# A routed feed-forward stage on eight cores: results gathered back in two shares of the tokens instead of scattered

## The chip, the cores and the metric

One Trainium2 chip, all eight NeuronCores, one launch. Two batches of four layer stages are computed; four cores share a batch. The stage that is changed, the routed experts of layer 0, is computed in full by every core for its batch, so no core waits for another inside it. The metric is the device time of the slowest core, in microseconds. Cores 0 to 3 are one die, cores 4 to 7 the other.

## The reference

Four residual blocks follow each other on 2048 tokens of width 128. Each adds the layer norm of a sublayer of the layer norm of x. The changed stage is the second one:

```python
logits = flat @ router_w.T                      # 8 experts
probs = jax.nn.softmax(logits)
topk_p, topk_i = jax.lax.top_k(probs, 2)
topk_w = topk_p / topk_p.sum(-1, keepdims=True)
for e in range(E):
    out = out + _mlp(flat, w_fc[e], w_proj[e]) * combine[:, e:e + 1]
out = out + _mlp(flat, shared_fc, shared_proj)  # _mlp: relu(x @ w_fc.T)^2 @ w_proj.T, width 512
```

So each token needs two of eight experts, and a shared one that all tokens pass.

## The kernel before

**Tokens and tiles.** The 2048 tokens are 16 chunks of 128 (four groups of four chunks, in the code `t` or `g`). Their 4096 choices are sorted by expert into tiles of 128 slots. Each expert fills up its last tile with free slots, so up to 39 tiles (`TILES`) are made for any routing. The number of a tile's expert is only known on the chip: `tile_offset` holds the offset of its weights, and PE, DVE and ACT load it into a register.

**Finding the order.** DVE picks the two experts of each token (`pick`), counts places with matrix products on PE, and has for each choice a position (tile and column). It then builds one-hot tables, `column_hot` (which column), `tile_hot` and `tile_choice` (which tile, times the token's number), in L904 to L914. 32 matmuls (`choices`, L761) multiply them, and DVE turns the result into `source` (the token row that a slot gathers; row 0, which is no token's, for a free slot) and `target` (where its result goes), L918 to L922. After that DVE computes the gates.

**The loop over the tiles.** POOL gathers a tile's 128 token rows from the DRAM tensor `token_rows` by an indirect DMA (`gather`, L1056), at first 16 tiles ahead (`LEAD`), and makes with each tile or pair of tiles one of the 32 gate diagonals (`diagonal`, L1053). PE transposes up to four gathered tiles in one go (`turn_in`, L782, six steps ahead of the first of them, `AHEAD`), DVE copies them out (L951). For a tile, PE makes four fc matmuls (`tile_fc`, L803) into one of four banks (`Z`), DVE rectifies (L962), ACT squares (L1031), and three steps later (`BEHIND`) PE makes the four projection matmuls (`tile_project`, L814). ACT also copies the next tile's fc weights (L1036). DVE copies two projected tiles at a time (L974, `RETURNS`) into one of 16 places of `y_sb`, and POOL scatters each tile with an indirect DMA to the DRAM tensor `back` (L1074), whose rows are in the order of the tokens.

**After the loop.** SyncE waits for all scatters and reads `back` with four transfers of 512 KB, one for each group (L714). PE adds, for each chunk, its two results times the two gate diagonals onto the shared expert's result (L845), and the group is normalized, added to x and normalized again for the next stage, group by group in an interleaved order (`in_turn`: moments L244 and L247, rstd on ACT L252, scaling L260 on DVE and L274 on ACT; POOL adds for the first three groups, DVE for the last, L986). The four groups' shared expert is computed on PE with `fc(g)` (L207 to L209) and `project(g)` (L737): groups 0 to 3's fc and groups 0, 1 and half of 2's projection stand ahead of the loop, the rest behind it. The next stage begins on PE at L1165, behind a barrier (L158) of the core's engines.

## Time and profile before

| | us |
|---|---|
| median of 3 runs | 469.71 |
| lowest, highest | 464.98, 471.34 |
| the profiled execution | 462.12 |
| its span on the slowest core (3) | 460.3 |
| PE, DVE, ACT, POOL busy on core 3 | 343.7, 264.3, 240.2, 182.2 |

The experts' stage lies at about 60 to 239 us of the span of core 3, the two stages of layer 1 behind it. In the profile's 40 slices (11.5 us each) POOL is busy nine tenths only in slices 9 to 16, which are the loop; the GB/s are about 40 there and reach 147 in slice 19, where SyncE reads the results. A share of busy time over the whole span says little here, as each stage has another limit. All times in what follows are microseconds from the start of the span of the core that is named.

### The profile page before, as it was taken

Reading aid. Unit: us, or ns where it says so; the run is one execution under the profiler, and the core shown is the slowest. Engines: PE = TensorE matmul, PEld = TensorE weight load, DVE = VectorE, ACT = ScalarE, POOL = GpSimd, SP = SyncE. Lnnn points to the kernel's source line nnn. Section 1 sums busy time; section 2 is a strip of 40 time slices with the busy share of each in tenths; the row PEclk is TensorE's granted clock in tenths of the full one; section 3 lists DMA queues with packets and bytes.
Section 4 is the critical chain, followed back from the end, with each engine's and each line's share of the span. In section 5 each row is a group of like instructions: output and inputs, shape, how many; then the busy total and the mean of one; then the engine's idle time right before and its main releaser. Section 6 shows DMA issues by size and latency. Waiting matters only on the chain. (4 is left out here: it accounts for less than half of the span.)

```text
span 460.3 us, 7386 instructions; the slowest of 8 cores (449.8 to 460.3 us)
## 1 busy us (share of the span) xinstructions
PE 343.7 (75%) x2398; PEld 293.2 (64%) x2398; DVE 264.3 (57%) x717; ACT 240.2 (52%) x588; POOL 182.2 (40%) x194
## 2 busy tenths in 40 slices
PE   0997489959767767996629482978699759798973
PEld 0696377859666756994526382756598547577852
DVE  5388937125223234420667966899855348977535
ACT  4634626846334345310558313778576537779652
POOL 0322221885888887550212950447700004440000
PEclk9999559999988999998759795999889979999998
DMA  6596020121111116015107030011100000110000
GB/s 158 76 295 246 1 76 17 46 41 31 40 41 46 42 41 41 36 41 147 49 6 280 0 115 1 1 43 27 36 1 1 0 0 14 46 35 2 1 0 23
DMA packets 14313, 24.68 MB, mean 54 GB/s; under 512 B 4131, under 2 KB 10276, under 8 KB 13636
## 3 DMA queue, kind: packets, MB, share of 16 engines
q1 hardware_dynamic: 11636, 19.03, 14.3%
q0 software_dynamic: 2496, 5.12, 5.3%
q8 instruction: 20, 0.33, 0.3%
q14 instruction: 17, 0.14, 0.1%
q10 hardware_dynamic: 144, 0.07, 0.1%
HBM read 18.11 MB, written 3.87 MB: 48 GB/s over the span
## 5 line engine op out<-in xcount | busy, mean ns | idle before, releaser
L962 DVE TENSOR_SCALAR results<-bank 128x512 f32<-128x512 f32 x39 | 26.7, 690 | 65.6 <-PE bank L803 38.7
L1056 POOL DMA_INDIRECT tiles<-token_rows,source x39 | 39.4, 1010 | 25.9 <-DVE source L920 18.5
L1909 POOL TENSOR_TENSOR pre_cen<-pre_cen,pre_xn 128x320 f32<-128x320 f32 (+2 forms) x16 | 16.0, 1001 | 81.0 <-DVE pre_cen L1732 80.9
L1074 POOL DMA_INDIRECT back<-xn_tokens,target x39 | 38.5, 987 | 22.2 <-DVE xn_tokens L974 13.0
L207 PE MATMUL bank<-hs_hi,wi_hi 128*128 128x320 f32 (+2 forms) x64 | 25.9, 405 | 16.1 <-DVE hs_lo L1717 8.7
L252 ACT ACTIVATE rstd<-moments,eps 128x4 f32<-128x4 f32 (+2 forms) x26 | 7.7, 296 | 46.4 <-DVE moments L247 46.3
L1031 ACT ACTIVATE results<-results 128x512 f32<-128x512 f32 x19 | 12.0, 630 | 35.0 <-DVE results L962 26.0
L207 PEld LDWEIGHTS bank<-hs_hi,wi_hi 128*128 128x128 f32 x64 | 13.4, 209 | 24.6 <-issue 9.5
L1031 ACT ACTIVATE hidden<-results 128x512 f32<-128x512 f32 x20 | 12.5, 626 | 24.8 <-DVE results L962 19.8
L803 PE MATMUL bank<-xt,w_own 128*128 128x128 f32 x168 | 23.9, 284 | 1.1 <-issue 0.9
L814 PE MATMUL bank<-wpj,results 128*128 x152 | 22.7, 296 | 2.4 <-DVE xn_tokens L974 1.2
L814 PE MATMUL bank<-wpj,hidden 128*128 x160 | 23.0, 285 | 1.5 <-issue 1.2
L1629 PE MATMUL bank<-pre_sq,pair_ones 128*128 128x320 f32 (+2 forms) x64 | 23.1, 443 | 0.1
L803 PEld LDWEIGHTS bank<-xt,w_own 128*128 128x128 f32 x168 | 21.7, 199 | 2.0 <-issue 1.7
L814 PEld LDWEIGHTS bank<-wpj,results 128*128 128x128 f32 x152 | 20.1, 205 | 4.2 <-issue 4.2
L1909 POOL TENSOR_TENSOR post_sq<-post_sq,pre_xn 128x320 f32<-128x320 f32 (+2 forms) x16 | 16.8, 1049 | 15.0 <-DVE post_sq L1732 14.7
L782 PE MATMUL bank<-ident,tiles 128*128 128x128 f32 x39 | 6.9, 298 | 21.2 <-DMA tiles<-token_rows,source 17.1
L814 PEld LDWEIGHTS bank<-wpj,hidden 128*128 128x128 f32 x160 | 20.7, 200 | 2.1 <-issue 2.1
L1833 ACT ACTIVATE pre_sq<-bank 128x320 f32<-128x320 f32 (+2 forms) x32 | 13.8, 430 | 15.7 <-PE bank L209 15.7
L1573 PEld LDWEIGHTS bank<-kr,qr 128*128 128x128 f32 x152 | 21.1, 201 | 0.8
L1727 DVE SCALAR_TENSOR_TENSOR pre_xn<-bank,vec,rot 128x320 f32<-128x320 f32 (+2 forms) x32 | 17.6, 551 | 6.3 <-PE bank L209 5.8
L208 PE MATMUL bank<-hs_lo,wi_hi 128*128 128x320 f32 (+2 forms) x64 | 21.2, 332 | 0.0
(343 smaller groups left out, 1069.3 us busy)
## 6 DMA issues: line engine op xcount, KB each, us to landing
raw<-in_wi SPq DMA_DIRECT2D x2, 1280.0 KB, 7.6
w_fc<-in_wfcT SPq DMA_DIRECT2D x1, 2304.0 KB, 17.5
wpj<-in_wpjT SPq DMA_DIRECT2D x1, 2304.0 KB, 22.4
vb<-vt SPq DMA_DIRECT2D x17, 128.0 KB, 3.0
results<-back SPq DMA_DIRECT2D x4, 512.0 KB, 9.5
wl<-in_wl SPq DMA_DIRECT2D x2, 789.0 KB, 23.1
rot<-in_rot SPq DMA_DIRECT2D x1, 1408.0 KB, 11.9
x_tokens<-in_x SPq DMA_DIRECT2D x4, 256.0 KB, 5.5
```

Of the source, the lines that this page charges most:

```text
L207: nc.tensor.matmul(to, w_hi, x_hi, start=True, stop=False)
L208: nc.tensor.matmul(to, w_hi, x_lo, start=False, stop=False)
L803: mm = nc.tensor.matmul(z_bank[i % Z][:, cs], w_tile[i % FETCHED][:, cs], xt[:, n % TURNED, i - TURNS[n].start, :], start=True, stop=True)
L814: mm = nc.tensor.matmul(y_bank[n % 2][:, at * P:(at + 1) * P], hidT[i % HIDDEN][:, j * P:(j + 1) * P], wpj_flat[:, bass.ds(offset + j * P, ...
L962: nc.vector.tensor_scalar(rectified[i % 2], z_bank[i % Z][:, :], 0.0, None, ALU.max).then_inc(S["r"][0], 1)
L1031: nc.scalar.activation(hidT[i % HIDDEN], rectified[i % 2], ACT.Square).then_inc(S["hidT"][0], 1)
L1056: nc.gpsimd.indirect_dma_start(tiles[:, i, :], None, token_rows, bass.IndirectOffsetOnAxis(source[:, i:i + 1], 0)).then_inc(s_tile[TURN_OF ...
L1074: nc.gpsimd.indirect_dma_start(back, bass.IndirectOffsetOnAxis(target[:, i:i + 1], 0), y_sb[:, i % BACK, :], None).then_inc(s_back[i % BAC ...
L1573: mm = nc.tensor.matmul(to[:, m * P:(m + 1) * P], qr[:, m, 2 * c + w, :], kr[:, m, k0:k0 + P], start=False, stop=(m == NM - 1), skip_group ...
L1629: nc.tensor.matmul(bank[b][2][:, 0:width], pair_ones[:, :], sq["pre"][:, b, 0:width], start=True, stop=True).then_inc(S["nrm"][b], 1)
L1727: nc.vector.scalar_tensor_tensor(xn["pre"][:, b, 0:width], bank[b][1][:, 0:width], vec[:, l, s0 + 1:s0 + 2], rot[:, t0 + 1, cols], ALU.mul ...
L1909: nc.gpsimd.tensor_tensor(t3, t3, xn["pre"][:, b, 0:width], ALU.add).then_inc(S["t3"][b], 1)
```

## The change

The tokens are split into two shares, chunks 0 to 11 and chunks 12 to 15 (`EARLY` = 12). Each share is sorted into tiles of its own: 31 for the first and 15 for the second, 46 in all (`TILES_OF`). DVE builds the tables of share 0, turns them into `source`, computes the gates, and then does the same for share 1; the choices no longer count in twos, which saves the shift, and `target` is gone.

POOL scatters nothing. DVE copies four projected tiles at a time, SyncE writes them in the order of the tiles to `made[0]` or `made[1]` (with two buffers, `STORES`), and POOL gathers the results back by `made_at`, a chunk and a choice at a time (`take_back`): 24 gathers when all tiles of share 0 are stored (`stored(0)`), with the last 12 diagonals between them, then 8 when share 1 is stored. They land in the space of the first 32 of `tiles`. A gather of tokens now waits until tile i - 12 has been rectified (`LEAD`).

There are five z banks in place of four, projections run five tiles behind, six `hidT` in place of four, seven weight buffers in place of six; a turn stands five steps ahead, the first four turns hold two tiles each. The shared expert's `fc(3)` and all of `project(2)` move behind the loop, `project(3)` becomes `project_last`. The sums of groups 0 to 2 are each made when their eight gathers have landed, those of the last group chunk by chunk (`last_sum`) in four banks. Groups 0 and 1 are normalized together, group 2 after them, the last one by itself; all additions to x are on DVE. In a step, ACT copies weights before it squares.

```diff
-TILES = (TOP * N + E * (P - 1)) // P
...
+EARLY = CHUNKS - NC
+CHUNKS_OF = [range(0, EARLY), range(EARLY, CHUNKS)]
+SHARES = len(CHUNKS_OF)
+TILES_OF = [(TOP * len(cs) * P + E * (P - 1)) // P for cs in CHUNKS_OF]
+FIRST_OF = [sum(TILES_OF[:part]) for part in range(SHARES)]
+TILES = sum(TILES_OF)
...
-FIRST_TURNS = [2, 2]
+FIRST_TURNS = [2] * 4
...
-RETURNS = ranges([2] * 19 + [1])
-TILE_COLS = TILES + TILES % 2
-LEAD = 4 * BATCH
-BACK = 16
-BEHIND = 3
+BACK = 4
+RETURNS = ranges([min(BACK, count - i) for count in TILES_OF for i in range(0, count, BACK)])
+STORES = 2
+LEAD = 12
+BEHIND = 5
...
-        TURN_STEPS = [max(tiles_of.start - AHEAD, n) for n, tiles_of in enumerate(TURNS[1:])]
+        FETCHED = 7
+        AHEAD, TURNED = 5, 3
+        EARLY_STEPS = [0, 1, 3, 6, 9, 12, 15]
+        TURN_STEPS = EARLY_STEPS + [tiles_of.start - AHEAD for tiles_of in TURNS[1 + len(EARLY_STEPS):]]
...
+        ring = sbe("ring", [P, 10, FF])
...
+        y_sb = xn_tokens[:, CHUNKS - BACK * STORES:CHUNKS, :]
...
+        DIAGONALS = [(1, c) for c in range(EARLY)] + [(0, c) for c in range(KEPT_SUMS * NC)] + LATE_DIAGONALS
...
+        z_bank = fc_bank + [two[3][0], two[0][1], two[2][0]]
...
-                for i in range(BACK):
-                    sp.wait_ge(s_back[i], 16 * len(range(i, TILES, BACK)))
-                for t in range(NG):
-                    sp.dma_start(results[:, t * NC:(t + 1) * NC, :, :],
-                                 back[t * G * TOP:(t + 1) * G * TOP, :].rearrange("(c p k) d -> p c k d", p=P, k=TOP)).then_inc(s_read[t], 16)
+                for n, tiles_of in enumerate(RETURNS):
...
+                    sp.wait_ge(S["y"][0], tiles_of.stop)
+                    sp.dma_start(made[part][rows, :].rearrange("(c p) d -> p c d", p=P), y_sb[:, at:at + len(tiles_of), :]).then_inc(s_made[n % STORES], 16)
...
+                def choices(part, k):
+
+                    pe.wait_ge(S["hot"][0], TOP * part + k + 1)
+                    pe.wait_ge(S["taken"][0], 2 * (TOP * part + k + 1))
...
-                choices(0)
+                choices(0, 0)
                 project(0, range(1, 2))
-                choices(1)
+                choices(0, 1)
                 project(0, range(2, NC))
                 fc(2)
+                for k in range(TOP):
+                    choices(1, k)
                 project(1)
-                fc(3)
-                project(2, range(0, NC // 2))
...
-                project(2, range(NC // 2, NC))
-                project(3)
-
                 pe.wait_ge(S["r"][0], TILES)
+                fc(NG - 1)
...
+                project(2)
...
+                        mm = nc.tensor.matmul(to, diag[k][c], results[:, c, k, :], start=False, stop=(last and k == TOP - 1))
...
+                for t in range(NG - 1):
+                    pe.wait_ge(S["diag"][0], 1 + max(n for n, (k, c) in enumerate(DIAGONALS) if c // NC <= t))
+                    pe.wait_ge(s_back[t], 16 * TOP * NC)
...
+                        mm = weighted(sum_bank[t][:, c * P:(c + 1) * P], t * NC + c, c == NC - 1)
...
+                project_last()
...
+                for c in range(NC):
+                    pe.wait_ge(s_last[c], 16 * TOP)
+                    weighted(last_bank[c][:, 0:P], EARLY + c, True).then_inc(S["last_sum"][0], 1)
...
+                def choice_tables(part, cs):
...
+                def sources(part):
+                    cols = slice(FIRST_OF[part], FIRST_OF[part] + TILES_OF[part])
+                    dve.wait_ge(S["slot_of"][0], part + 1)
+                    step(nc.vector.tensor_reduce(number[:, cols], choice_bank[part][:, 0:2 * TILES_OF[part]].rearrange("p (h i) -> p i h", h=2), AX, ALU.add))
+                    nc.vector.tensor_scalar(source[:, cols], number[:, cols], float(1 - P), 0.0, ALU.add, ALU.max).then_inc(S["pos"][0], 1)
+
+                choice_tables(0, CHUNKS_OF[0])
...
+                choice_tables(1, CHUNKS_OF[1])
...
+                sources(1)
...
                     for n, tiles_of in enumerate(RETURNS):
-                        if step_ == tiles_of.stop + BEHIND:
...
+                            if n >= STORES:
+
+                                dve.wait_ge(s_made[n % STORES], 16 * (n // STORES))
+                            count, at = len(tiles_of), n % STORES * BACK
                             nc.vector.tensor_copy(y_sb[:, at:at + count, :], chunks(y_bank[n % 2][:, :])[:, 0:count, :]).then_inc(S["y"][0], count)
...
+                for ts in (range(0, KEPT_SUMS), range(KEPT_SUMS, NG - 1)):
...
+                add(t)
+                next_moments(dve, S, t)
+                next_dve_scale(dve, S, t)
...
-                rectify_square(3)
...
                         nc.scalar.activation(w_tile[step % FETCHED], w_fc[:, bass.ds(offset, FF)], ACT.Copy).then_inc(S["wt"][0], 1)
...
+                rectify_square(NG - 1)
...
+                def take_back(c, k, done):
...
+                    nc.gpsimd.indirect_dma_start(results[:, c, k, :], None, made[part], bass.IndirectOffsetOnAxis(made_at[:, k, c:c + 1], 0)).then_inc(done, 16)
...
+                def stored(part):
...
+                        pool.wait_ge(s_made[b], 16 * len([n for n in range(b, len(RETURNS), STORES) if part or RETURNS[n].stop <= TILES_OF[0]]))
...
                 pool.wait_ge(S["pos"][0], 1)
...
+                for i in range(TILES):
...
+                        pool.wait_ge(S["pos"][0], 2)
...
+                        pool.wait_ge(S["r"][0], i - LEAD + 1)
                     gather(i)
...
-                    if i % 2:
+                    if i % 2 and i // 2 < TOP * CHUNKS - len(LATE_DIAGONALS):
                         diagonal(i // 2)
-                for i in range(TILES):
-                    if i + LEAD < TILES:
-                        gather(i + LEAD)
-                    if i == 0:
-                        pool.wait_ge(S["pos"][0], 2)
-                        pool.wait_ge(S["hid"][0], NG * NF)
-                    pool.wait_ge(S["y"][0], i + 1)
-                    nc.gpsimd.indirect_dma_start(back, bass.IndirectOffsetOnAxis(target[:, i:i + 1], 0), y_sb[:, i % BACK, :], None
```

The order on POOL from the end of the loop's gathers on. Before, each gather stands with a scatter to `back`; the piece is one of 23 alike, followed by scatters alone:

```order
L1056 DMA tiles<-token_rows,source 128x128
L1074 DMA back<-xn_tokens,target 9088x128
L1053 TENSOR_SCALAR pre_cen<-ident,rs 128x128
L1056 DMA tiles<-token_rows,source 128x128
L1074 DMA back<-xn_tokens,target 9088x128
```

After, from the last gathers of tokens to the first and the last gathers of results (`made`):

```order
L1122 DMA tiles<-token_rows,source 128x128 x6
L1127 DMA tiles<-made,made_at 128x128 x2
L1119 TENSOR_SCALAR tables<-ident,rs 128x128
L1127 DMA tiles<-made,made_at 128x128 x2
L1119 TENSOR_SCALAR tables<-ident,rs 128x128
...
L1119 TENSOR_SCALAR column_hot<-ident,rs 128x128
L1127 DMA tiles<-made,made_at 128x128 x8
```

The 39 scatters are gone from between the gathers, and 32 gathers of results stand behind all gathers of tokens.

The order on PE ahead of the first turn, before: the last of `project(1)`, the first of `fc(3)`'s twelve matmuls of 512 columns, half of `project(2)`, then the turn:

```order
L737 MATMUL bank<-wpj,post_xn 128x128 x2
L207 MATMUL bank<-in_hi,w_hi 128x512
L208 MATMUL bank<-in_lo,w_hi 128x512
...
L209 MATMUL bank<-in_hi,w_lo 128x512
L737 MATMUL bank<-wpj,pre_sq 128x128 x2
L737 MATMUL bank<-wpj,post_sq 128x128 x2
L737 MATMUL bank<-wpj,pre_sq 128x128 x2
L737 MATMUL bank<-wpj,post_sq 128x128 x2
L782 MATMUL bank<-ident,tiles 128x128 x2
```

After, from the choices of share 1 (eight matmuls, ahead of `project(1)`) to the first turn:

```order
L786 MATMUL bank<-tables,column_hot 128x30 x8
L761 MATMUL bank<-wpj,pre_xn 128x128 x2
L761 MATMUL bank<-wpj,post_xn 128x128 x2
...
L761 MATMUL bank<-wpj,pre_xn 128x128 x2
L761 MATMUL bank<-wpj,post_xn 128x128 x2
L808 MATMUL bank<-ident,tiles 128x128 x2
```

`fc(3)` and half of `project(2)` no longer stand between `project(1)` and the turn.

The order on PE behind the last tile's projection, before: the last of `project(3)`, the two copies of `acc`, the first sum:

```order
L737 MATMUL bank<-wpj,pre_xn 128x128 x2
L737 MATMUL bank<-wpj,post_xn 128x128 x2
L838 MATMUL bank<-acc,ident 128x512 x2
L845 MATMUL bank<-results,pre_cen 128x128
L845 MATMUL bank<-results,column_hot 128x128
```

After: the last of `fc(3)`, the copies, `project(2)`, the first sum:

```order
L215 MATMUL bank<-in_hi,w_lo 128x512
L862 MATMUL bank<-acc,ident 128x512 x2
L761 MATMUL bank<-wpj,pre_sq 128x128 x2
...
L761 MATMUL bank<-wpj,post_sq 128x128 x2
L867 MATMUL bank<-tiles,tables 128x128
L867 MATMUL bank<-tiles,column_hot 128x128
```

`fc(3)` now stands behind the loop, and `project(2)` behind the copies.

## Rows read from the trace of the kernel before

**Rows 1.** Cores: span and mean granted clock of TensorE.

```profile
core 6: 459.5 us, clock 0.892
```

**Rows 2.** Windows, core 3: busy us per engine, PEclk, DMA share, GB/s.

```profile
72.75:77.85 5.10, 4.36 (x48) 4.01 (x49) 4.58 (x8) 4.33 (x10) 0.00 (x0) 1.00 0.00 0
112.00:145.00 33.00, 22.60 (x181) 21.66 (x179) 10.60 (x19) 13.52 (x22) 27.92 (x33) 0.95 0.16 43
```

**Rows 3.** Timeline of POOL, core 3: start, us, operation [idle before].

```profile
111.29 1.03 POOL L1056 DMA_INDIRECT tiles<-token_rows,source  x1 [0.17 <-issue]
112.59 1.00 POOL L1074 DMA_INDIRECT back<-xn_tokens,target  x1 [0.27 <-issue]
...
177.15 1.03 POOL L1056 DMA_INDIRECT tiles<-token_rows,source  x1 [0.17 <-issue]
```

**Rows 4.** Timeline of PE, core 3, around two turns.

```profile
120.22 0.66 PE L782 MATMUL bank<-ident,tiles 128*128 128x128 f32 x4 [3.27 <-DMA tiles<-token_rows,source]
121.05 1.15 PE L814 MATMUL bank<-wpj,results 128*128 x8 [0.18 <-issue]
122.04 1.06 PE L803 MATMUL bank<-xt,results 128*128 128x128 f32 x8
...
123.83 1.06 PE L803 MATMUL bank<-xt,w_own 128*128 128x128 f32 x8
...
132.70 1.12 PE L782 MATMUL bank<-ident,tiles 128*128 128x128 f32 x4 [3.92 <-DMA tiles<-token_rows,source]
```

**Rows 5.** Timeline, core 3, from the loop's end to the next stage.

```profile
210.00 2.53 SPq L714 DMA_DIRECT2D results<-back  x4
...
219.33 0.89 DVE L244 BATCH_NORM_STATS2 stat<-bank 128x6 f32<-128x128 f32 x4 [13.49 <-PE bank L845]
...
228.18 1.34 DVE L260 TENSOR_SCALAR xn_tokens<-bank,moments,rstd 128x128 f32<-128x128 f32 x4
...
238.93 1.30 PE L1165 MATMUL bank<-ident,xn_tokens 128*128 128x128 f32 x5 [12.97 <-PEq L158]
```

**Rows 6.** Groups by line, DVE, core 3, 64 to 92 us: busy, mean ns.

```profile
L909 DVE TENSOR_TENSOR column_hot<-column_of,columns_of 128x2048 bf16<-128x2048 bf16 x2 | 2.4, 1220 | 0.0
```

**Rows 7.** Timeline, core 3, around the first tiles.

```profile
79.28 1.15 POOL L1056 DMA_INDIRECT tiles<-token_rows,source  x1 [18.52 <-DVE source L920]
...
86.50 0.48 PE L207 MATMUL bank<-in_hi,w_hi 128*128 128x512 f32 x1
...
91.72 1.01 POOL L1056 DMA_INDIRECT tiles<-token_rows,source  x1 [0.17 <-issue]
91.77 0.38 PE L782 MATMUL bank<-ident,tiles 128*128 128x128 f32 x2
...
93.05 1.13 PE L803 MATMUL bank<-xt,w_own 128*128 128x128 f32 x8 [0.90 <-issue]
...
94.77 1.01 POOL L1056 DMA_INDIRECT tiles<-token_rows,source  x1 [0.17 <-issue]
```

**Rows 8.** The tile tiles, core 6: its transfers.

```profile
DMA to landing us min/median/max: 2.4/2.6/7.1
```

**Rows 9.** DMA issues: bytes of one, median us to landing.

```profile
x_tokens<-in_x SPq DMA_DIRECT2D x4, 256.0 KB, 5.5
...
out<-xw SPq DMA_DIRECT2D x2, 128.0 KB, 1.7
```

**Rows 10.** Timeline of DVE, core 3: what it waits for.

```profile
123.77 0.69 DVE L962 TENSOR_SCALAR results<-bank 128x512 f32<-128x512 f32 x1 [2.17 <-PE bank L803]
...
128.41 0.69 DVE L962 TENSOR_SCALAR results<-bank 128x512 f32<-128x512 f32 x1 [3.62 <-remote]
...
133.14 0.69 DVE L962 TENSOR_SCALAR results<-bank 128x512 f32<-128x512 f32 x1 [2.09 <-remote]
```

**Rows 11.** Timeline, core 6, the same moment.

```profile
123.80 1.06 PE L803 MATMUL bank<-xt,w_own 128*128 128x128 f32 x8
...
124.89 0.69 DVE L962 TENSOR_SCALAR results<-bank 128x512 f32<-128x512 f32 x1 [1.10 <-PE bank L803]
```

More of the change, by code:

```diff
@@ L638, in sandwich_kernel @@
         linear_scope.close()
-        S = sems("moe", row_names("post") + " done " + row_names("next"), NG)
-        S |= sems("moe", "fc relu hid proj acc none sub expd route mask count counted slots totals pos columns hot taken slot_of gates diag sums  xT xt wt first_wt z r hidT yp y offsets", 1)
+        S = sems("moe", row_names("post") + " sums done " + row_names("next"), NG)
+        S |= sems("moe", "fc relu hid proj acc none sub expd route mask count counted slots totals pos columns hot taken slot_of gates made_at diag last_sum xT xt wt first_wt z r hidT yp y offsets", 1)
         s_tile = [nc.alloc_semaphore(f"s_tile{i}") for i in range(len(TURNS))]
-        s_back = [nc.alloc_semaphore(f"s_back{i}") for i in range(BACK)]
+        s_made = [nc.alloc_semaphore(f"s_made{i}") for i in range(STORES)]
         s_rows = nc.alloc_semaphore("s_rows")
-        s_read = [nc.alloc_semaphore(f"s_read{t}") for t in range(NG)]
+        s_back = [nc.alloc_semaphore(f"s_back{t}") for t in range(NG - 1)]
+        s_last = [nc.alloc_semaphore(f"s_last{c}") for c in range(NC)]
         tiles = sbe("tiles", [P, TILES, P])
@@ L692, in sandwich_kernel @@
         once_hot = column_hot[:, :, :, :].rearrange("p n d c -> p (n d c)").bitcast(F32)
[L693 removed]
+        diag = [[tables[:, c, :] for c in range(CHUNKS)], [once_hot[:, c * P:(c + 1) * P] for c in range(CHUNKS)]]
+        KEPT_SUMS = 2
         fc_bank = [two[0][0], two[1][0]]
@@ L925, in _ @@
+                sources(0)
                 dve.wait_ge(S["expd"][0], 2)
@@ L943, in _ @@
                 nc.vector.tensor_copy(w_tile[0], w_fc[:, bass.ds(offset, FF)]).then_inc(S["first_wt"][0], 1)
+                sources(1)
+                for part, cs in enumerate(CHUNKS_OF):
+                    of = slice(cs.start, cs.stop)
+                    nc.vector.tensor_scalar(made_at[:, :, of], positions[:, :, of], float(-(RAISED + FIRST_OF[part]) * P), None, ALU.add).then_inc(S["made_at"][0], 1)
                 def turned_in(n):
@@ L953, in _ @@
                 turned_in(0)
-                for step_ in range(TILES + BEHIND + 1):
+                for step_ in range(TILES + BEHIND):
                     i = step_
```

287 lines of the change are left out of this document (159 added, 128 removed).

## The prediction

> **What bounds the kernel now.** I read the cores first, then the stretches around the experts' loop, then the timelines of POOL and PE. The reader is to see that core 6, on the other die, ends as late as the profiled core 3 [rows 1], and that in 112 to 145 us POOL is busy for 27.9 of 33 us, more than PE, DVE or ACT [rows 2].
>
> POOL sets the pace of the loop. For each tile it issues one gather, one scatter and one diagonal, back to back: a gather starts at 111.29, and the 21st after it at 177.15, which is 65.86 us or 3.14 us a tile [rows 3]. PE turns four tiles at a time, and the turn waits for the last gather: 120.22, then 132.70, so 12.5 us for four tiles, with PE idle for 3.3 and 3.9 us before it [rows 4]. Where no gather is missing, PE needs 1.79 us a tile (one fc at 122.04, the next at 123.83), plus 0.83 us for each turn (120.22 to 121.05), of which I count 0.45 us as its own time, so some 0.11 us a tile: **1.90 us** [rows 4].
>
> After the loop comes a tail with little in it: the four reads are issued at 210.00, the first sum is ready at 219.3, and the next stage starts at 238.9 [rows 5]. From there to the end (221.4 us) nothing is changed.
>
> **The change, part by part.** All sums are in times of core 3.
>
> *Head.* The first gather waits for the choice tables. For share 0 they have 12 of 16 chunks and 31 of 40 columns. The tables take DVE 4.58 us in 72.75 to 77.85 [rows 2], of which column_hot 2.4 [rows 6]; by size this part shrinks to 12/16 and the other 2.2 to 12/16 of 31/40, so to 1.8 and 1.3, 1.5 us less. One small operation goes (0.2), more waits between operations cost some 0.6. First gather 79.3, then **78.2**. On PE fc(3) and half of project(2) stood between 86.5 and the first turn at 91.77 [rows 7]: 5.2 us leave, some 0.7 us of choice matmuls and waits come, and the turn moves to 87.3. DVE has more to do before it (tables of share 1, at 4/16 and 15/40 of the old size 1.0 us and with their small operations about 2.9 us; second sources and made_at 0.8) and by my sum is free at 87.2: hidden, but only just; each us more would show in full. The first tile starts at **88.3** instead of 93.05, 4.7 us earlier.
>
> *Loop.* 46 tiles in place of 39 (31 and 15). POOL has no scatters any more: a gather and half a diagonal, 3.05 us for two gathers (91.72 to 94.77) [rows 7], 1.53 us a tile. PE becomes the bound at 1.90. At the start POOL is behind: tile 23 is gathered at 78.2 + 23 x 1.53 = 113.4, lands 2.6 us later [rows 8] at 116, which is when PE gets to the turn of step 15. From step 19, at 122.7, PE runs alone: 16 steps to step 35 are 30.4 us, 153.1.
>
> Added are waits for free slots. A slot without a token gathers row 0 of token_rows; before there are 39 x 128 - 4096 = 896 of them, after 46 x 128 - 4096 = 1792, 896 in each share, and the last tiles of each share are wholly free. A gather lands after 2.4 to 2.6 us, but up to 7.1 [rows 8]. I read the long ones as the wholly free tiles, with 128 reads of one row each; the trace has no row that shows it. Bounds: nothing, or 3 x 4.5 us in each share. I take 4 us for tiles 28 to 30 and 2.5 us for tile 43, whose turn stands ahead of project(30): twelve tiles of lead hide the rest. Step 35 at **159.6**.
>
> *Stores.* SyncE now writes four tiles at a time. Project(30) ends at 161.4, the copy of up to 0.7 us follows, and the store lands after 1.7 to 5.5 us (the nearest transfers: 128 KB out and 256 KB in) [rows 9]; I take 3. POOL can begin to take back at **165.1**.
>
> *Taking back.* 24 gathers and 12 diagonals for share 0, a pattern like gather, scatter, diagonal, so 3.14 us a chunk: 37.7 us, to 202.8. Then 8 gathers at 1.27 (1.00 and the gap of 0.27 [rows 3]): the last starts at 211.7 and lands 2.6 us later and a little, **214.5**. What PE has to do meanwhile is hidden: fc(45) at about 178.6 and five projections to 187, fc(3) and the two copies of acc about 6, project(2) 3.6, so the sums 0 and 1 at about 199 to 201, the sum 2 when its chunks land at 204.4. Four groups of normalization took 18 to 19 us in a row (219.3 to 238.9) [rows 5]; three of them now run before 212, leaving one.
>
> *Tail.* The last sum 0.5, moments 0.6, rstd 0.6, four scalings on DVE 1.3 [rows 5], the sum with x 0.6 to 1.5, moments 1.2, rstd 0.6, scale 0.9: 6.9 us in the middle, then 1.4 us to the next stage as before. It starts at 214.5 + 6.9 + 0.5 + 1.4 = **223.3** instead of 238.9. That is 15.6 us less of a span of 460.3 (462.1 us for the execution). The median of the runs shown is 469.7, 7.6 us above it; I take the same saving there: **454 us**.
>
> **The rivals.** *PE's ends are seen late.* On core 3 fc(12) ends at 124.89 by its record (123.83 + 1.06), but DVE starts on it at 128.41; its starts at 123.77, 128.41 and (two tiles on) 133.14 make 3.1 us a tile, though PE issued them at 1.79 [rows 4, 10]. On core 6 DVE starts at once (123.80 + 1.06, then 124.89) under the same POOL load [rows 11]. Today this costs nothing, as POOL allows no more than 3.14 us a tile. Five banks, and projections five tiles behind, hide up to some 7 us of it. While POOL takes back without a pause the pace of 3.1 would hold the last 8 tiles of such a core: step 38 at 165, the last end seen at 190, the last y at 197, fc(3), acc and project(2), seen as late, 15 us more, the first sum at 214, and then four groups of normalization in 22 us: next stage at 237 to 239. The slowest core counts, so **466 us** (460 to 472).
>
> *The same, in the whole loop; this is the slower side.* If the pace p is above 1.90 from the first tile, step 35 lies at 88.3 + 35p and the stage ends 65.2 us later, 1.4 of them the barrier. It decides from p = 2.43, where the next stage starts at 238.9; at 2.75 it is 11 us later. Against it: POOL, at one gather a tile, has pauses of a fifth of the time, and without them on core 3 the lateness never grew beyond the 3.1 us that POOL took for a tile. For it: nothing in the trace shows that the pauses are enough. Price: **482 us** at 2.8.
>
> *The gathers back do not overlap.* If each of the 32 waited for the landing of the one before, at 2.6 us [rows 8], they would take 83 us in place of 49, and the time were **488 us**. Against it: the gathers from token_rows start at half that distance [rows 7]. The Trainium skill, "DMA: Bandwidth & Descriptors", section "Rules for kernel authors", says that many small transfers are to be coalesced, as under 64 KB mostly overhead is paid; this change goes the other way, from four reads of 512 KB to 32 gathers of 64 KB. By the fit of its section on one DMA (2.0 us and the bytes at 436 GB/s) 32 in series take 32 x 2.15 = 69 us, an estimate from that page, which would make it 473 us.
>
> *The loop is better than I think*: free slots cost nothing and the store lands in 2 us. Then the start of taking back moves from 165.1 to 157.6, and the time is **446 us**.
>
> *The change does not bring what it says*: with the tail bound by POOL's 32 gathers, the loop could be as fast as it likes. That holds in my own forecast: 165.1 + 37.7 + 10.1 is the chain, and only what comes before project(30) moves it.
>
> **How the numbers follow.** Forecast 454 (447 to 460): 0.50. Better, 442 to 447: 0.13. Late ends in the part of taking back, 460 to 473: 0.24. Slower, above 473: 0.13, of which 0.02 are gathers that do not overlap. The range reaches from the better case to the end of the late one: 444 to 473. Faster by over 2% is below 460.3, about what a measurement of this kernel can tell: 0.61. Within 2%: 0.26. Slower, above 479: with the upper part of the last cases 0.13.
>
> **What would show it.** Right, step by step: first gather near 78, first tile near 88, turns at 7.6 us for four tiles in the middle of the loop with no wait for gathers but at steps 23 and 35; POOL's first gather from made near 165, its last near 212; next stage near 223. The chain of the experts' end on POOL, not on DVE. If DVE still waits for PE's matmuls with long idle times on some cores, and the first sum comes after 210 there, the late ends decide. It is wrong if a turn waits at every fourth tile, if the tables of share 1 hold DVE beyond the first turn, or if a gather from made takes longer than one from token_rows: 0.1 us more on each is 3.2 us.

## The result and the profile after

| | before | changed |
|---|---|---|
| median, us | 468.08 (4 runs) | 479.74 (4 runs) |
| lowest to highest | 464.98 to 471.34 | 476.45 to 480.32 |
| profiled execution | 462.12 | 476.45 |
| its span on core 3 | 460.3 | 474.7 |

The ratio is 1.023, 95% interval 1.014 to 1.033: the change makes the kernel slower; whether by more than 2% is open. (In some executions a die runs some per cent longer at a lower granted clock; the ratios leave those out, the medians hold all executions.) The page and the cores of the changed kernel; the row of core 6 answers to [rows 1]:

```profile
span 474.7 us, 7738 instructions; the slowest of 8 cores (452.1 to 474.7 us)
PE 370.5 (78%) x2517; PEld 320.0 (67%) x2517; DVE 273.8 (58%) x736; ACT 251.1 (53%) x602; POOL 176.9 (37%) x196
```

```profile
core 0: 452.1 us, clock 0.909
core 1: 470.7 us, clock 0.894
core 2: 457.1 us, clock 0.855
core 3: 474.7 us, clock 0.865
core 5: 459.1 us, clock 0.847
core 6: 455.0 us, clock 0.859
```

Cores 1 and 3 are 14 to 23 us longer than cores 0 and 2, which run the same program beside them. Before, they were 1 to 11 us longer. Two things happened at once: no core gained what was forecast, and two lost more than the others. The stretches of the loop, cores 3, 0, 1 and then core 5 (length, busy us of PE, PEld, DVE, ACT, POOL, granted clock, DMA share, GB/s; they answer to [rows 2]):

```profile
130.00:160.00 30.00, 30.00 (x227) 30.00 (x227) 13.65 (x21) 16.31 (x27) 16.90 (x20) 0.81 0.29 57
```

```profile
130.00:160.00 30.00, 30.00 (x271) 30.00 (x271) 14.99 (x24) 18.79 (x32) 19.09 (x22) 1.00 0.51 61
```

```profile
130.00:160.00 30.00, 29.64 (x264) 29.41 (x264) 15.40 (x26) 19.56 (x33) 19.55 (x23) 1.00 0.58 69
```

```profile
130.00:160.00 30.00, 25.30 (x206) 25.08 (x205) 12.25 (x18) 15.02 (x24) 14.05 (x17) 0.89 0.59 58
```

PE is the engine that is busy now, as the change intends. But on core 3 it is granted 0.81 of 2.4 GHz, between the chip's two levels (1.2 and 2.4 GHz), and 227 matmuls fit in 30 us; core 2 has the same. Cores 0 and 1 of the same die are granted 1.00 in the same stretch, and 271 and 264 matmuls fit. On core 5 it waits for a sixth of the time, and the DMA engines are busy for 0.59 of it. The turns on core 5 (against [rows 4]) stand 5.8 to 8.2 us apart, except for two (12.4 and 10.0 us); the first of these waited for a gather:

```profile
124.23 0.60 PE L808 MATMUL bank<-ident,tiles 128*128 128x128 f32 x4
...
136.68 1.12 PE L808 MATMUL bank<-ident,tiles 128*128 128x128 f32 x4 [4.70 <-DMA tiles<-token_rows,source]
```

The same core's last copy of share 0 and POOL's first gather back, 12.45 us after POOL's last gather of tokens:

```profile
164.49 0.56 DVE L1016 COPY xn_tokens<-bank 128x384 f32<-128x384 f32 x1 [0.61 <-PE bank L840]
...
172.83 0.94 POOL L1127 DMA_INDIRECT tiles<-made,made_at  x1 [12.45 <-issue]
```

The copy ends at 165.05, and POOL, which waits for its store, goes on 7.8 us later; the store itself takes 7.0 us from issue to landing.

What is long is the landing of the last gathers of each share, where most of the free slots are, and of those right behind them. In this trace of core 5 tiles 28 to 31 land after 7.2, 9.7, 11.1 and 11.2 us, tiles 32 to 35 after 8 us, tiles 43 to 45 after 7.0 to 10.9, and most others after 2.4 to 3.6. Tile 31 is the first of share 1; its gather stands behind those of the last tiles of share 0, and the turn at 136.68 waits for it.

Last, core 3 from the first gather back to the next stage, the counterpart of [rows 5, 10]:

```profile
181.16 0.94 POOL L1127 DMA_INDIRECT tiles<-made,made_at  x1 [10.31 <-issue]
...
197.02 0.82 PE L829 MATMUL bank<-xt,ring 128*128 128x128 f32 x5 [0.16 <-issue]
...
204.65 0.69 DVE L1006 TENSOR_SCALAR ring<-bank 128x512 f32<-128x512 f32 x1 [3.12 <-remote]
...
226.20 0.94 POOL L1127 DMA_INDIRECT tiles<-made,made_at  x1 [0.27 <-issue]
...
229.56 0.89 DVE L250 BATCH_NORM_STATS2 stat<-bank 128x6 f32<-128x128 f32 x4 [15.19 <-remote]
...
253.75 2.58 PE L1248 MATMUL bank<-ident,xn_tokens 128*128 128x128 f32 x11 [16.93 <-PEq L164]
```

PE's last fc ends at 197.8, and DVE takes it up at 204.65. DVE's last rectifies start 3.1 to 3.8 us apart (187.12, 190.93, 193.98, 197.07, 200.84, 204.65). The first sum is taken up at 229.56, when POOL's last gather is over. Core 2, the same places:

```profile
189.03 1.06 PE L829 MATMUL bank<-xt,ring 128*128 128x128 f32 x8
...
190.12 0.69 DVE L1006 TENSOR_SCALAR ring<-bank 128x512 f32<-128x512 f32 x1 [0.57 <-issue]
...
206.51 0.89 DVE L250 BATCH_NORM_STATS2 stat<-bank 128x6 f32<-128x128 f32 x4 [9.51 <-PE bank L867]
...
235.50 1.73 PE L1248 MATMUL bank<-ident,xn_tokens 128*128 128x128 f32 x7 [8.78 <-PEq L164]
```

There the last fc, which ends at 190.09, is taken up at 190.12, and the first sum at 206.5, 17 us before POOL's last gather (223.4). Core 1 was granted 1.00 in the loop and still began its next stage 15 us after core 2:

```profile
175.75 0.94 POOL L1127 DMA_INDIRECT tiles<-made,made_at  x1 [13.88 <-issue]
...
205.51 0.69 DVE L1006 TENSOR_SCALAR ring<-bank 128x512 f32<-128x512 f32 x1 [4.63 <-remote]
...
250.86 1.51 PE L1248 MATMUL bank<-ident,xn_tokens 128*128 128x128 f32 x6 [13.82 <-PEq L164]
```

Its last fc ends at 196.1 and is taken up 9.4 us later. So the late ends need no low clock.

### The profile page after: what moved, and what is told of

The parts are those of the page before. It is cut to its first block and busy times, and to the rows that moved or that the text cites. A ratio compares the mean times of both kernels' runs of the same rounds, so it can differ in the third digit from the quotient of the medians.

```text
span 474.7 us, 7738 instructions; the slowest of 8 cores (452.1 to 474.7 us)
## 1 busy us (share of the span) xinstructions
PE 370.5 (78%) x2517; PEld 320.0 (67%) x2517; DVE 273.8 (58%) x736; ACT 251.1 (53%) x602; POOL 176.9 (37%) x196
## 5 line engine op out<-in xcount | busy, mean ns | idle before, releaser
L1006 DVE TENSOR_SCALAR ring<-bank 128x512 f32<-128x512 f32 x46 | 31.8, 691 | 61.9 <-PE bank L829 35.4
L840 PE MATMUL bank<-wpj,ring 128*128 x240 | 38.8, 305 | 2.4 <-issue 1.8
L1127 POOL DMA_INDIRECT tiles<-made,made_at x32 | 31.0, 967 | 17.5 <-issue 17.5
L840 PEld LDWEIGHTS bank<-wpj,ring 128*128 128x128 f32 x240 | 34.2, 215 | 4.8 <-issue 4.6
L829 PE MATMUL bank<-xt,ring 128*128 128x128 f32 x200 | 30.7, 305 | 2.0 <-DVE xt L995 1.8
L829 PEld LDWEIGHTS bank<-xt,ring 128*128 128x128 f32 x200 | 28.4, 220 | 2.6 <-DVE xt L995 2.0
L1084 ACT ACTIVATE ring<-w_fc 128x512 f32 x25 | 15.8, 630 | 22.2 <-PE bank L829 15.0
L1090 ACT ACTIVATE ring<-ring 128x512 f32<-128x512 f32 x30 | 18.9, 630 | 13.9 <-DVE ring L1006 9.5
L215 PE MATMUL bank<-hs_hi,wi_lo 128*128 128x320 f32 (+2 forms) x64 | 21.1, 329 | 0.0
L1084 ACT ACTIVATE w_own<-w_fc 128x512 f32 x20 | 12.6, 629 | 16.0 <-PE bank L829 11.6
```

The source lines that it names most:

```text
L215: return nc.tensor.matmul(to, w_lo, x_hi, start=False, stop=True)
L829: mm = nc.tensor.matmul(z_bank[i % Z][:, cs], w_tile[i % FETCHED][:, cs], xt[:, n % TURNED, i - TURNS[n].start, :], start=True, stop=True)
L840: mm = nc.tensor.matmul(y_bank[n % 2][:, at * P:(at + 1) * P], hidT[i % HIDDEN][:, j * P:(j + 1) * P], wpj_flat[:, bass.ds(offset + j * P, ...
L1006: nc.vector.tensor_scalar(rectified[i % 2], z_bank[i % Z][:, :], 0.0, None, ALU.max).then_inc(S["r"][0], 1)
L1084: nc.scalar.activation(w_tile[step % FETCHED], w_fc[:, bass.ds(offset, FF)], ACT.Copy).then_inc(S["wt"][0], 1)
L1127: nc.gpsimd.indirect_dma_start(results[:, c, k, :], None, made[part], bass.IndirectOffsetOnAxis(made_at[:, k, c:c + 1], 0)).then_inc(done, 16)
```

## The experiments

Theory A: on some cores PE's ends come late while POOL issues indirect transfers without a pause. Theory C: a loop in which PE never pauses is granted 0.81. Theory E: free slots, all of which read row 0, make gathers long. The letters between them are rivals, told with the run that they belong to. The first four kernels ran on one chip, once each.

**Results brought back without POOL.** The 32 gathers become plain transfers:

```diff
+                            sp.dma_start(results[:, c, k, :], made[part][n * P:(n + 1) * P, :]).then_inc(s_last[c - EARLY] if part else s_back[c // NC], 16)
...
-                        take_back(c, k, s_back[c // NC])
```

> The changed kernel, but the 32 gathers back are plain transfers of 64 KB by SyncE, of rows in the order of the tiles: the same bytes, other rows, so the sums are of other tokens' results. POOL issues nothing behind the loop but its 12 diagonals. Theory A (PE's ends are seen late on cores 1 and 3 because POOL issues indirect transfers without a pause): DVE's last rectify on core 3 starts at once after PE's last fc (7 us late in the changed kernel), the first sum is seen before 220, and the next stage of cores 1 and 3 starts within 4 us of that of cores 0 and 2 (now 251 and 254 against 232 and 236). Slowest core 455 to 463. Rival B (the lateness comes from the traffic of results itself, whoever issues it, or from PE): cores 1 and 3 stay 12 us or more behind, slowest core above 470.

Measured: 450.2 us, against 459.5 of the kernel before beside it. Cores 1 and 3 take 442.5 and 444.8 us. PE's last fc on core 3 and DVE's take-up:

```profile
183.28 1.06 PE L845 MATMUL bank<-xt,ring 128*128 128x128 f32 x8
184.38 0.69 DVE L1022 TENSOR_SCALAR ring<-bank 128x512 f32<-128x512 f32 x1 [1.09 <-PE bank L845]
```

It ends at 184.34 and is taken up at 184.38. The lateness is gone with POOL's gathers; rival B falls for these bytes, which still move, but as plain transfers. Two parts of the forecast missed. The slowest core, now core 6 at 448.4, is below 455. And the next stages of cores 1 and 3 (222.0, 224.9) are 7 to 11 us behind those of cores 0 and 2 (214.2, 215.4), not 4: their last fc is already 6 to 10 us behind, without being taken up late.

**POOL silent until all is stored.**

```diff
-                stored(0)
+                stored(1)
                 pool.wait_ge(S["made_at"][0], SHARES)
```

> The changed kernel, but POOL waits for the stores of both shares before its first gather back, so that it is silent while PE does the last tiles, fc(3) and project(2). Theory A: on cores 1 and 3 the last fc and the last projections are seen at once, all y are stored near 205, and from there 32 gathers and 12 diagonals take 46 us on every core: next stage at 258 to 265, and cores 1 and 3 no later than 4 us behind the others of their die. Slowest core 478 to 486. Rival B: the last rectify on core 3 is still 5 us or more late with POOL silent, and its next stage comes after 270.

Measured: 479.8 us. On core 3 the last fc ends at 184.3 and is seen at 184.3, so the lateness is gone with POOL's silence: theory A again. All cores pay the taking back in full. Cores 1 and 3 are 4 to 8 us over cores 0 and 2, more than forecast, and the next stages come at 242 to 257, not at 258 to 265.

**A lighter loop.**

```diff
-                    for j in range(NF):
+                    for j in range(2):
                         mm = nc.tensor.matmul(y_bank[n % 2][:, at * P:(at + 1) * P], hidT[i % HIDDEN][:, j * P:(j + 1) * P], wpj_flat[:, bass.ds(offset + j * P, P)],
...
```

> The changed kernel with two of the four projection matmuls of each tile left out (results are wrong by the half of the sum), so that PE's work for a tile falls by a quarter. Theory C (in the loop of the changed kernel PE has no pauses left and is granted 0.81 on several cores, which makes a tile 2.3 us there instead of 1.93): the granted clock in the stretch of the loop is 0.9 or more on all cores, and the first gather back of core 3 comes near 165 in place of 181. Rival D (the clock is what this chip grants in this execution, whatever the loop does): 0.81 stays on two or more cores, and the first gather back still moves by a quarter of PE's time at that clock, to 168 to 172.

Measured: 466.9 us; core 3 465.1, core 1 448.8. The first gather back of core 3 came at 171.0, between the two forecasts, with a granted clock of 0.87 to 1.00 in the loop on all cores. Of PE's work a quarter was gone, and the first gather back came no earlier than with the full work at full clock on another chip (167.5 and 169.1, below). So at full clock PE alone does not set it: here it waited 9 to 25 us for gathers. Core 3 had a late end of 8.8 us again. Between C and D this run did not decide; later ones did.

**Free slots read rows of their own.**

```diff
+    c["free_row"] = (P - 1 + 1 + (P * np.arange(TILES)[None, :] + i[:, None]) % N).astype(np.float32)
...
-                    nc.vector.tensor_scalar(source[:, cols], number[:, cols], float(1 - P), 0.0, ALU.add, ALU.max).then_inc(S["pos"][0], 1)
+                    step(nc.vector.scalar_tensor_tensor(free_f[:, cols], number[:, cols], 0.0, free_row[:, cols], ALU.is_equal, ALU.mult))
+                    nc.vector.scalar_tensor_tensor(source[:, cols], number[:, cols], float(1 - P), free_f[:, cols], ALU.add, ALU.add).then_inc(S["pos"][0], 1)
```

> The changed kernel, but a free slot gathers a row of its own (1 + (128 tile + slot) mod 2048) in place of row 0; one more small operation of DVE ahead of each share's gathers. Theory E (128 reads of one row make the gathers of free tiles long): the longest landing of a gather falls from 13 us to under 4, PE's waits for gathers on core 4 fall from 24 us to under 6, the first gather back on the cores of die 1 comes 3 to 8 us earlier; the slowest core, 1 or 3, which waited only 2.5 to 8 us for gathers, gains at most 4 us. Rival F (the long landings come from the load of all eight cores on the DMA engines): landings stay above 8 us.

Measured: 464.1 us, cores 0, 2 and 4 to 7 at 438.6 to 446.7, cores 1 and 3 at 456.5 and 462.3. The landings of `tiles` on core 5, changed kernel first (they answer to [rows 8]):

```profile
DMA to landing us min/median/max: 2.4/2.8/11.2
```

```profile
DMA to landing us min/median/max: 2.4/2.6/4.2
```

And the last copy of share 0 and the first gather back on core 5 with spread slots:

```profile
156.50 0.56 DVE L1019 COPY xn_tokens<-bank 128x384 f32<-128x384 f32 x1
...
159.93 0.94 POOL L1130 DMA_INDIRECT tiles<-made,made_at  x1 [6.49 <-issue]
```

The copy comes 8.0 us earlier than in the changed kernel (164.49), and POOL goes on 2.9 us after it in place of 7.8. Of the 12.9 us in all, 4.9 come through a store of SyncE that was on its way together with the long gathers, and 5.2 are the waits of two turns (4.70 and 0.49). The other 2.8 can't be put down to the slots: the clock in 130 to 160 us was 0.89 on this core in one execution and 1.00 in the other. The gathers of tiles 28 to 35 and 43 to 45 land in 2.5 to 3.7 us now, so rival F falls. The gain was put too low: 3 to 8 us were forecast for the first gather back of die 1, and at most 4 for the slowest core, which took 12.4 us less than in the changed kernel (with 1.00 in its loop in place of 0.81).

**The changed kernel again, and three with spread slots,** on another chip, on which the late cores were 5 and 7.

The changed kernel without an edit:

> The changed kernel itself once more, beside the kernel before and the next runs. Theory A (late ends on cores 1 and 3 while POOL takes back): their next stage 12 us or more behind the earliest core of their die, and they are the slowest cores. Theory C (a loop with a PE that never pauses is granted 0.81): 0.81 in the loop on several cores again, first gather back of core 3 near 181. Rival D (the clock of 0.81 belonged to that one execution): 0.9 to 1.0 in the loop, the first gather back near 171 to 175, and a time of 468 to 474, within 3% of the kernel before. Time by C 474 to 480.

Measured: 477.4 us, ratio to before 1.016 (1.003 to 1.030). In one run, of 475.0 us, cores 5 and 7 took 469.7 and 473.2, the others 445 to 456. In the profiled execution, of 482.3 us, cores 0 and 1 were granted 0.81 in the loop and began to take back at 179.1 and 179.5, cores 2 and 3 had 0.96 to 1.00 and began at 169.1 and 167.5. On cores 5 and 7 the last fc was taken up 6.5 and 8.6 us late, on cores 0 to 4 at once. Theory C has the time right (474 to 480) and 0.81 on two cores, though not on core 3, where it looked for it; rival D, which put the clock down to the first execution, does not.

Spread slots, the edit above:

> The kernel with spread free slots, timed. By theory E (each of the 896 free slots of a share read row 0; the wait at the end of each share sets when POOL may take back) 8 to 14 us faster than the changed kernel, and 0 to 6 us slower or faster than the kernel before, since the late ends on cores 1 and 3 remain: 460 to 466 us.

Measured: 464.3 us; ratio to before 0.989 (0.984 to 0.994). It beats both kernels, the one before by 1%. Its cores show what is left:

```profile
core 0: 444.1 us, clock 0.861
...
core 5: 459.0 us, clock 0.910
...
core 7: 463.0 us, clock 0.904
```

**Diagonals out of the taking back:**

```diff
...
+                    elif i - EARLY < TOP * CHUNKS:
+                        diagonal(i - EARLY)
...
-                    diagonal(TOP * CHUNKS - len(LATE_DIAGONALS) + c)
```

> Spread free slots, and the 12 last diagonals made between the gathers of tokens (from gather 24 on, one each) in place of between the gathers back. Theory A: the stretch in which POOL issues without a pause behind the loop falls from 47 to 38 us; the cores without late ends gain 8 to 9 us of the tail as their chain is POOL's; on cores 1 and 3 the last PE events are seen when POOL ends, 9 us earlier, unless the denser loop makes the events in it late. Time 452 to 457 us. Rival G (the denser loop, with 2.1 us of POOL's work for a tile and no pauses, makes cores 1 and 3 late already there): 462 or more.

Measured: 478.8 us, 1.021 (1.007 to 1.035). Rival G in time, but not by its mechanism: the loop was on time up to 165, and then, with 24 gathers behind each other and nothing between them, the late cores all but stood. Cores 0 and 7, DVE on core 5, and PE on core 5:

```profile
core 0: 442.3 us, clock 0.860
...
core 7: 476.6 us, clock 0.885
```

```profile
186.85 0.37 PE L831 MATMUL bank<-xt,w_own 128*128 128x128 f32 x1 [3.38 <-issue]
...
188.30 0.37 PE L831 MATMUL bank<-xt,w_own 128*128 128x128 f32 x1 [1.08 <-issue]
...
199.24 1.29 DVE L1009 TENSOR_SCALAR ring<-bank 128x512 f32<-128x512 f32 x2 [16.22 <-remote]
```

DVE waits 16 us for a z, and PE, which makes eight such matmuls in 1.06 us elsewhere, shows single ones 1.45 us apart. It runs on from 199.3, 6.5 us after POOL's 24th gather has ended (192.8). Cores 0 to 3 of this run, with the same order, take 441 to 445 us, 2 us less than with the diagonals in place, where theory A said 8 to 9: their last gather starts 6 to 9 us earlier, but from it to the next stage they take 15 to 17 us in place of 11.

The same with fc(3) ahead of the loop (and its `rectify_square` on ACT):

```diff
                 project(1)
+                fc(NG - 1)
...
                 pe.wait_ge(S["r"][0], TILES)
-                fc(NG - 1)
```

> As the run before, and fc(3) of the shared expert back ahead of the loop. It takes four handshakes of PE and ACT out of the stretch in which POOL takes back, and adds 2.8 us of PE ahead of the first turn. Theory A: each handshake costs 3 to 4 us on cores 1 and 3 there, so they gain more than the 2.8 us: 448 to 454 us; the cores of die 1 lose up to 2.8 us. Rival: the handshakes lay beside the taking back and cost nothing: 2 to 3 us slower than the run before.

Measured: 472.4, 480.1, 481.6 and 482.5 us; in the three long executions cores 6 and 7 had a mean clock of 0.83 to 0.84, in the first 0.88 to 0.89. 472.4 is 6 us less than the run before and 8 more than spread slots alone. One such execution does not prove a gain, and it makes up for no more than half of what the dense gathers cost. The 448 to 454 us of theory A did not come.

**Busy without transfers, and a pause after each gather,** on the first chip again, as all that follow. The first has SyncE's `read_back` and spread slots, and on POOL, twice a chunk:

```diff
-                        take_back(c, k, s_back[c // NC])
+                        fill()
...
+                    nc.gpsimd.tensor_scalar(scratch[:, :], w_fc[:, 0:200], rs[:, 0, 0:1], None, ALU.mult).then_inc(s_filled, 1)
```

> Spread free slots, results brought back by plain transfers of SyncE (rows in the order of the tiles, so other tokens' results), and POOL, in place of its 32 gathers back, makes 32 multiplications of 128 x 200 elements, about 1 us each, and the 12 diagonals in the same places. Theory A1 (it is the issuing of indirect transfers that makes PE's ends late): no event of PE is more than 1 us late behind the start of taking back on any core; next stage of all cores within 5 us of each other; 440 to 447. Rival A2 (any POOL that is busy without a pause does it): two cores of one die see their last fc 5 us or more late, 455 or more.

Measured: 447.0 us, every core between 442.1 and 445.1 us; last fc on time on all. (A second execution took 469.3, with a mean clock of 0.80 to 0.81 on cores 2 to 5 where the first had 0.86.) A1: it is the indirect transfers that POOL issues, not POOL's work. Whether it is the issuing of them or their traffic of single rows is not separated, as this run and the first replaced both.

The second, with spread slots:

```diff
-                    if i % 2 and i // 2 < TOP * CHUNKS - len(LATE_DIAGONALS):
+                    if i % 2 and i // 2 < TOP * CHUNKS - TOP * EARLY:
                         diagonal(i // 2)
...
                         take_back(c, k, s_back[c // NC])
-                    diagonal(TOP * CHUNKS - len(LATE_DIAGONALS) + c)
+                        diagonal(TOP * CHUNKS - TOP * EARLY + TOP * c + k)
```

> Spread free slots, and 12 of the diagonals of the loop moved into the taking back, so that each of its first 24 gathers has a diagonal behind it (0.6 us of work and 0.2 of issue without a transfer), and the loop has fewer. Theory A with the pauses as the measure (no diagonal between the gathers back: up to 30 us late; one for two gathers: up to 9; so one for each: less): the last fc on the late cores is under 4 us late. The taking back is 12 x 0.8 = 9.6 us longer for all: cores without late ends 450 to 456, late ones 455 to 462. Rival: the lateness is the same 8 to 9 us, the late cores at 470.

Measured: 467.6 us. The last fc was taken up at once on all eight cores, within 0.04 us, cores 1 and 3 among them. From the last gather back to the next stage cores 0 to 3 took 11.4 to 12.1 us, where the late cores of the run with spread slots alone took 27.6 and 28.0. The price is 53 us from the first to the last gather back, in place of 45 to 50. At full clock the late cores should gain 7 to 12 us by it, an estimate: first gathers back at 165.3 and 163.8, as with spread slots alone, plus 53.2 and 12.1, against next stages at 238.0 and 241.6. It does not show in the time, as this execution had a low clock. Cores 3 and 5 in the loop:

```profile
130.00:160.00 30.00, 30.00 (x228) 30.00 (x227) 13.16 (x21) 16.40 (x27) 12.38 (x14) 0.81 0.20 56
```

```profile
130.00:160.00 30.00, 30.00 (x271) 30.00 (x271) 16.09 (x24) 19.84 (x32) 12.74 (x15) 1.00 0.23 63
```

PE never pauses on either, and is granted 0.81 on one and 1.00 on the other: 228 matmuls against 271. All four cores of die 0 had 0.81, all of die 1 1.00. First gathers back: 179.2 and 157.9. The kernel before with spread slots (below) had a die at a low clock as well; its core 3:

```profile
130.00:160.00 30.00, 24.66 (x164) 23.13 (x163) 9.58 (x17) 10.79 (x18) 24.74 (x29) 0.78 0.14 43
```

POOL makes its pace: from the first to the last gather cores 0 to 2, at 0.74 to 0.81, take 96.1 to 96.4 us, and the cores of die 1 take 95.7 to 96.8 (core 3 takes 100.2). What the low clock costs there is 4 to 5 us ahead of the loop. So theory C falls in the form in which it was put (with spread slots alone all eight cores had 1.00 in this stretch, with PE busy throughout), and D holds with an addition: the clock comes and goes by die, or by two cores of a die as in the changed kernel, and the loop that PE bounds pays for it. No edit here sets the clock; this rests on comparing cores and executions.

**Spread slots and a paced taking back:**

```diff
                 for c in range(EARLY):
+                    if c < 8:
+                        pool.wait_ge(S["r"][0], min(TILES, TILES_OF[0] + BEHIND - 1 + 3 * c // 2))
+                    else:
+                        pool.wait_ge(S["yp"][0], [38, 41, 44, TILES][c - 8])
```

> Spread free slots, and POOL waits, ahead of each chunk of gathers back, until DVE has rectified the tiles that it should have by then at PE's undisturbed pace (1.5 tiles a chunk), for the last four chunks until the projections have ended. Without late ends nothing waits; with them POOL pauses, and by theory A the events get through in the pause. Late cores then end 4 to 12 us earlier than with spread slots alone: 452 to 460 in all. Rival: the pauses cost as much as the late ends did: 462 to 466, no change against spread slots alone (464).

Measured: 463.5 us, 0.993 (0.987 to 0.9995) of before. The last fc was at most 4.7 us late (core 1), but the ratio is no better than that of the spread slots alone: the rival's forecast.

**The kernel before with spread slots,** the same edit in its `source` (there in units of two):

```diff
-                step(nc.vector.tensor_scalar(source_i[:, :], number[:, :], float(TOP - TOP * P), 0.0, ALU.add, ALU.max))
+                step(nc.vector.scalar_tensor_tensor(free_s[:, :], number[:, :], 0.0, free_row[:, :], ALU.is_equal, ALU.mult))
+                step(nc.vector.scalar_tensor_tensor(source_i[:, :], number[:, :], float(TOP - TOP * P), free_s[:, :], ALU.add, ALU.add))
```

> The kernel before with spread free slots (rows of their own in place of row 0) and nothing else: its loop is bound by POOL at 3.14 us a tile, so only the last one or two turns, whose gathers landed up to 7 us late, gain: 0 to 4 us, same within 1% (463 to 468). Were the gain 8 us or more, the free slots alone, and not the order of the work, would be what the fast version gains.

Measured: 466.3 us, 0.998 (0.994 to 1.002): no change. The spread slots are worth some 13 us to the changed kernel (477.4 and 464.3 us on one chip) and nothing that shows to the old one, whose POOL hid them. In the trace of the old kernel the last three gathers, tiles 36 to 38, are the long ones (5.0, 6.1 and 7.1 us on core 6).

## Why the prediction was wrong

454 us was forecast, with a range of 444 to 473; 479.7 came. The step that failed is the one from the loop's end on: that what PE does while POOL takes back is hidden. On cores 1 and 3 it was not, and their next stage came 15 to 24 us behind that of the other cores. Those others began it at 229.9 to 235.5, 7 to 12 us after the forecast 223.3; had all cores been like them, the time would be 461 to 466 us, an estimate within the range. The second term that failed is the loop with the store, too short on every core. On core 3 the next stage began at 253.75, 30.5 us after the forecast, as follows.

- **Tail: +16.0 us.** From the last gather to the next stage 27.6 us on core 3, forecast 11.6; core 2 has 12.1. This is the rival "PE's ends are seen late", told with its place and its mechanism, at 0.24; even its pace of 3.1 us came, in the last rectifies. Four experiments show the cause (SyncE bringing back, POOL silent, POOL multiplying, a diagonal behind each gather): without POOL's dense indirect transfers the ends are on time. Its price was put at 12 us for the whole kernel, and it was set against a loop at full pace. It came on top of the terms below.
- **Head: +3.9 us.** The first tile came at 92.2 in place of 88.3, on a core that was granted 0.69 in 60 to 90 us. On core 5 (0.89) it came at 86.0. The head was sized right, even low; the clock was not in it. The tables of share 1 did not hold the turn.
- **Loop and store: +12.2 us** (first gather back 181.16, forecast 165.1). On core 3 the failed term is PE's pace of 1.90 us. It was read at full clock (1.00 in 120 to 125 us), and the old loop could not show its price at 0.81, as PE waited there anyway. 271 against 228 matmuls is a factor of 1.19, or 0.36 us a tile, 13 us over 36 steps; measured are 2.28 us from one rectify to the next on core 3 and 2.17 on core 2, with the same clock. In sum the pace took 16.4 us more than forecast, the waits for free slots 5.3 less (1.2 for 6.5), the store 1.1 more (4.1 for 3). The Trainium skill, "TensorE: Matmul & The Clock Gate", section "Seeing it yourself", names a current limit that takes a whole die to 13/16 of its clock while its cores run matmuls densely. The 0.81 of all four cores of a die in the run with a diagonal behind each gather agrees. Two results do not: eight busy cores at 1.00 with spread slots, and, in the changed kernel, cores 2 and 3 at 0.81 beside core 0 of the same die at 1.00, PE busy for all of the 30 us on each.
- **Free slots.** Where the clock was high they are the failed part of the same term. Their mechanism was put right: the long gathers are the last of each share and the ones behind them, and they are short with rows of their own. Core 5 waited 4.7 and 0.5 us for them (forecast 4 and 2.5) and 7.8 for the store (forecast 3).
- **Taking back: -1.6 us.** First to last gather in 45.0 us, forecast 46.6. Gathers back do overlap. The prediction's estimate of 69 us for 32 in series, from the Trainium skill, "DMA: Bandwidth & Descriptors", section "Anatomy of one DMA — SWDGE (gpsimd) path", did not come.

Core 1 is a check on the weight of the clock. At 1.00 in 130 to 160 us it began to take back at 175.75, 10.7 us after the forecast, and its next stage at 250.86, only 3 us before core 3. So the low clock alone does not make the kernel slow: where PE is fast the waits for free slots show, and a slow PE hides them. The two do not simply add up. First gathers back, in us:

| mean clock in 95 to 160 us | free slots read row 0 | free slots read rows of their own |
|---|---|---|
| 0.78 to 0.81 | 176.8 to 181.2 | 174.7 to 179.2 |
| 0.89 to 1.00 | 167.5 to 177.8 | 157.9 to 166.7 |

(Left the changed kernel, in both its profiled executions; right the runs with spread slots.) The forecast's 165.1 is met only where both are absent.

Two of the forecast's sums do not follow from its own numbers. At 1.90 us a tile from 88.3, step 19 is at 124.4 and not at 122.7, and the chain behind step 35 is 63.7 us (223.3 - 159.6), where the rival for the slower side has 65.2. Both are under 2 us and decide nothing.

No rival joined the three. The one for the slower side had a single pace above 2.43 us from the first tile on; core 3 ran at 2.28 in the loop and lost the rest behind it. On cores without late ends, next stages at 229.9 to 235.5 (before: 228.1 to 238.9) show what the new order gives when it works: next to nothing as it stands, and with spread slots 216.5 to 219.1 on the cores of die 0 in the run with spread slots alone.

Open is why one die has the late ends and the other has not, and why it is another die on another chip. That the recording of a profile has a part in it was not tried.

## What to carry to other kernels

When a change makes another engine the bound, price it at the lowest clock that an earlier execution showed and with its waits exposed: what the old bound hid (896 slots that read row 0, here doubled to 1792, and 0.81 on some cores) comes due. Padding in a gather wants addresses of its own; here that was worth 13 us. Where an engine issues indirect transfers back to back beside a chain of short handshakes, look at every core, and put other work between the transfers: one operation behind each gather removed the lateness here. Moving 12 short operations out from between the gathers, a small edit that was to save time, cost 14 us.

## What was unexpected in the hardware

- With 24 indirect gathers in a row (1.2 us each), the PE and DVE of four cores of one die all but stopped for some 30 us. With one short operation after each two of them the last z was up to 9.4 us late, on two or three cores of one die. With one after each gather, with plain transfers by SyncE, or with multiplications on POOL, it was 0.04 us. The other die had no more than 0.04 in any of these traces.
- In 155 to 160 and 160 to 165 us, with the last gathers of share 1 on their way, whose free slots all read one row, the DMA share of core 5 was 1.05 and 0.70 at 26 and 18 GB/s, and a store of another queue took 7.0 us from issue to landing. With rows of their own the stretch of the last gathers, 140 to 155 us, shows a share of 0.16 to 0.44 at 40 to 92 GB/s, and the store took 2.1 us.
- Within one execution one die was granted 0.81 and the other 1.00 for the same program, in the same 30 us; in another, two cores of a die had 0.81 and the other two 1.00.
